# Third edge stage of a graph network: plain f32 products over pairs of tiles in place of high and low halves

## The diff under test

In the third edge stage all values stay f32: the high and low copies, with the operations of ScalarE, VectorE and GpSimd that make them, are gone. Two tiles are handled together. Their attributes (2 x 64 columns) are turned by one transpose, and the attribute weights are laid out block-diagonally over the 128 rows, so that one 512-column matmul makes the gate's inputs of both tiles. Relu, sigmoid, gate sum and message work on 512 columns, and one operation makes four one-hot tiles. The bias row of W2 stays fp32r, now 128 rows by 512 columns. `onehot` becomes an f32 buffer for all stages. The numbers of waits and the depth of buffers change with it.

```diff
-MS = 4
-SUM_LAG = 4
-LOW_LAG = 5
+SUM_LAG = 3
-        weh, wel = sb("weh", [P, 2 * D], R32), sb("wel", [P, 2 * D], R32)
-        w2h, w2l = sb("w2h", [P, KC, D], R32), sb("w2l", [P, KC, D], R32)
+        w1e = sb("w1e", [P, 2, D])
+        wge = sb("wge", [P, 2, D])
+        w2s = sb("w2s", [P, KC, D])
         bpg = sb("bpg", [P, 2 * D])
         b2w = sb("b2w", [64, D])
-        b2h = sb("b2h", [64, D], R32)
-        ones_r = sb("ones_r", [64, P], R32)
+        b2h = sb("b2h", [P, 2, D], R32)
+        ones_r = sb("ones_r", [P, P], R32)
...
-        onehot = sb("onehot", [P, U, P], R32)
+        onehot = sb("onehot", [P, U, P])
...
+        attrT = sb("attrT", [P, 2, 2, P])
+        HT = sb("HT", [P, 2, 2 * D])
+        gs = sb("gs", [P, 2, 2 * D])
+        msg = st
...
             for h in range(2):
-                for k, w in enumerate((w1, wg)):
-                    load("parts", st[h * DE:(h + 1) * DE, 0, k * D:(k + 1) * D], w[D:D + DE, :])
-            load("parts", st[:, 1, :].rearrange("p (c o) -> p c o", c=KC), w2.rearrange("(c p) o -> p c o", p=P))
+                for to, w in ((w1e, w1), (wge, wg)):
+                    load("parts", to[h * DE:(h + 1) * DE, h, :], w[D:D + DE, :])
+            load("parts", w2s[:, :, :], w2.rearrange("(c p) o -> p c o", p=P))
...
-            def message_low(c, jj):
-
-                T, m = c * BODY + jj, jj % MS
-                pool.wait_ge(e["mh"], T + 1)
-                pool.wait_ge(done[2], T + 1 + BODY - MS)
-                nc.gpsimd.tensor_tensor(ml[:, m, :], msg[:, m, :], mh[:, m, :].bitcast(F32), ALU.subtract)\
-                    .then_inc(e["ml"], 1)
...
-            def part(raw_ap, high, low):
-                ch.step(V.tensor_copy(high, raw_ap))
-                ch.wait()
-                ch.step(V.tensor_tensor(low, raw_ap, high.bitcast(F32), ALU.subtract))
-
-            part(st[:, 0, :], weh[:, :], wel[:, :])
-            part(st[:, 1, :].rearrange("p (c o) -> p c o", c=KC), w2h[:, :, :], w2l[:, :, :])
...
-            def attr_low(c, jj):
-
-                T, o = c * BODY + jj, jj % 2
-                dve.wait_ge(e["atc"], T + 1)
-                V.tensor_tensor(attrT[DE:P, o, :], ps[0][0:DE, 0:P], attrT[0:DE, o, :].bitcast(F32), ALU.subtract)\
-                    .then_inc(e["atl"], 1)
-
-            def hidden_low(c, jj):
-
-                T, o = c * BODY + jj, jj % 2
-                dve.wait_ge(e["relu"], T + 1)
-                V.scalar_tensor_tensor(out=HTl[:, o, :, :].rearrange("p c n -> p (c n)"), in0=ps[1 + o][:, 0:D],
-                                       scalar=0.0, in1=HTh[:, o, :, :].rearrange("p c n -> p (c n)").bitcast(F32),
-                                       op0=ALU.max, op1=ALU.subtract).then_inc(e["htl"], 1)
-
-            def gate_sum(c, jj):
-
-                T, o = c * BODY + jj, jj % 2
-                dve.wait_ge(e["gp"], T + 3)
-                dve.wait_ge(e["sig"], T + 1)
-                V.tensor_tensor(gs[:, o, :], ps[3 + o][:, 0:D], G[:, jj % U, D:2 * D], ALU.add).then_inc(e["gs"], 1)
-
-            def message(c, jj):
-
-                T, o = c * BODY + jj, jj % 2
-                dve.wait_ge(e["sig"], T + 3)
-                dve.wait_ge(e["core"], T + 3)
-                dve.wait_ge(e["ml"], T + 1)
-                V.tensor_tensor(msg[:, jj % MS, :], ps[5 + o][:, 0:D], sg[:, o, :], ALU.mult).then_inc(e["msg"], 1)
-
-            def edge2_turn(c, first=False, last=False):
+            def hot_quad(c, i):
+
+                par, h = i * CH // U, i * CH % U
+                dve.wait_ge(rec_in[i], c * PER[2] + (BEFORE[2] + PER[2]))
+                if h == 0:
+                    dve.wait_ge(rec_in[i + 1], c * PER[2] + (BEFORE[2] + PER[2]))
+                    dst_of = rec[:, par * U * RW:(par + 1) * U * RW].bitcast(F32).rearrange("p (t w) -> p t w", w=RW)[:, :, 2]
+                    V.tensor_tensor(local[:, par, :], dst_of, node0[:, bass.ds(c * BODY + par * U, U)], ALU.subtract)\
+                        .then_inc(located, 1)
+                    dve.wait_ge(located, c * 2 + (par + 1 + TURNS * 2))
+                V.tensor_tensor(onehot[:, h:h + CH, :], lane[:, :].unsqueeze(1).broadcast_to([P, CH, P]),
+                                local[:, par, h:h + CH].unsqueeze(2).broadcast_to([P, CH, P]), ALU.is_equal)\
+                    .then_inc(hot[2], 1)
+
+            def gate_sum(c, p):
+
+                o, a = p % 2, 2 * p % U
+                dve.wait_ge(e["gp"], c * PAIRS + (p + 5))
+                dve.wait_ge(e["sig"], c * PAIRS + (p + 1))
+                V.tensor_tensor(gs[:, o, :].rearrange("p (t n) -> p t n", t=2),
+                                ps[2 + o][:, :].rearrange("p (t n) -> p t n", t=2), G[:, a:a + 2, D:2 * D], ALU.add)\
+                    .then_inc(e["gs"], 1)
+
+            def message(c, p):
+
+                o = p % 2
+                dve.wait_ge(e["sig"], c * PAIRS + (p + 3))
+                dve.wait_ge(e["core"], c * PAIRS + (p + 3))
+                dve.wait_ge(summed[2], c * PAIRS + (p + 1))
+                V.tensor_tensor(msg[:, o, :], ps[4 + o][:, :], sg2[:, o, :], ALU.mult).then_inc(e["msg"], 1)
+
+            def add_pair(c, p):
+
+                dve.wait_ge(summed[2], c * PAIRS + (p + 3))
+                for t in range(2):
+                    j = (2 * p + t) % BODY
+                    b = dve.snap(blk_regs[j], min_val=0, max_val=USED - 1)
+                    dve.wait_ge(done[2], c * BODY + (2 * p + t + BODY))
+                    a = acc_(b)
+                    V.tensor_tensor(a, a, ps[7][:, t * D:(t + 1) * D], ALU.add).then_inc(done[2], 1)
+
+            def edge2_turn(c, first=False):
 
                 if first:
                     load_blocks(0, c)
-                for j in range(BODY):
-                    if j == SUM_LAG and not first:
-                        load_blocks(0, c)
-                    make_hot(2, c * BODY + j, j, c)
-                    if not (last and j == BODY - 1):
-                        attr_low(c, j + 1)
-                    hidden_low(c, j)
-                    gate_sum(c, j)
-                    if not first or j >= 1:
-                        message(c, j - 1)
-                    if not first or j >= SUM_LAG:
-                        add_tile(2, c * BODY + (j - SUM_LAG), (j - SUM_LAG) % BODY, D, ps[7])
+                for p in range(PAIRS):
+                    if not first or p >= SUM_LAG:
+                        if p == SUM_LAG and not first:
+                            load_blocks(0, c)
+                        add_pair(c, p - SUM_LAG)
+                    if p % 2 == 0:
+                        hot_quad(c, p // 2)
+                    gate_sum(c, p)
+                    if not first or p >= 1:
+                        message(c, p - 1)
...
-            def attr_high(T, jj):
-
-                act.wait_ge(e["at"], T + 1)
-                act.wait_ge(e["gp"], T + 1)
-                A.activation(attrT[0:DE, jj % 2, :], ps[0][0:DE, 0:P], ACT.Copy).then_inc(e["atc"], 1)
-
-            def message_high(T, jj):
-
-                act.wait_ge(e["msg"], T + 3)
-                act.wait_ge(done[2], T + 1 + BODY - MS)
-                A.activation(mh[:, jj % MS, :], msg[:, jj % MS, :], ACT.Copy).then_inc(e["mh"], 1)
-
-            def gate_of(T, jj):
-                act.wait_ge(e["gs"], T + 1 + U)
-                act.wait_ge(e["msg"], T + 1)
-                A.activation(sg[:, jj % 2, :], gs[:, jj % 2, :], ACT.Sigmoid).then_inc(e["sig"], 1)
-
-            def act_step(T, j, first=False, last=False):
-                if not last:
-                    attr_high(T + 1, j + 1)
-                act.wait_ge(e["ht"], T + 1)
-                act.wait_ge(e["core"], T + 1)
-                A.activation(HTh[:, j % 2, :, :], ps[1 + j % 2][:, 0:D].rearrange("p (c n) -> p c n", c=KC), ACT.Relu)\
-                    .then_inc(e["relu"], 1)
-                if not first or j >= 1:
-                    gate_of(T - 1, j - 1)
-                if not first or j >= 2:
-                    message_high(T - 2, j - 2)
+            def attr_turned(c, i):
+
+                act.wait_ge(e["at"], c * RING + (i + 1))
+                act.wait_ge(e["gp"], c * PAIRS + (2 * i + 2))
+                A.activation(attrT[:, i % 2, :, :].rearrange("p t n -> p (t n)"), ps[6][:, 0:2 * P], ACT.Copy)\
+                    .then_inc(e["atc"], 1)
+
+            def hidden(c, p):
+
+                act.wait_ge(e["ht"], c * PAIRS + (p + 1))
+                act.wait_ge(e["core"], c * PAIRS + (p + 1))
+                A.activation(HT[:, p % 2, :], ps[p % 2][:, :], ACT.Relu).then_inc(e["relu"], 1)
+
+            def gate_of(c, p):
+                act.wait_ge(e["gs"], c * PAIRS + (p + 1 + U // 2))
+                act.wait_ge(e["msg"], c * PAIRS + (p + 1))
+                A.activation(sg2[:, p % 2, :], gs[:, p % 2, :], ACT.Sigmoid).then_inc(e["sig"], 1)
+
+            def act_turn(c, last=False):
+                for p in range(PAIRS):
```

(223 more changed lines are left out.)

## The computation

```python
# src, dst: 100,000 edges; edge_attr: 64 values per edge; x: 6,250 x 256
ei = jnp.concatenate([x[src], edge_attr], axis=-1)      # 100,000 x 320
core = jnp.maximum(ei @ W1 + b1, 0.0) @ W2 + b2         # W1 320x256, W2 256x256
gate = jax.nn.sigmoid(ei @ Wg + bg)                     # Wg 320x256
msg = gate * core
agg = jax.ops.segment_sum(msg, dst, num_segments=x.shape[0])
```

## The kernel as it stood

| what | value |
|---|---|
| time, median of three runs | 8392.98 us |
| profiled execution, span | 8388.8 us |
| TensorE busy over the span | 5935.1 us (71%) |
| VectorE busy over the span | 4873.8 us (58%) |
| GpSimd busy over the span | 5646.8 us (67%) |
| ScalarE busy over the span | 1589.4 us (19%) |
| 4600 to 5600 us: mean granted TensorE clock | 1.00 of full |
| 6000 to 6200 us (the next edge stage): the same | 0.72 of full |

### One profiled run, no edit

One profiled execution on the slowest core, in us unless ns is written; L12 is line 12 of the kernel. 1 busy time (PEld: TensorE's weight loads), 2 busy tenths in 40 slices (PEclk: granted clock), 3 DMA queues, 4 the chain that ended last, 5 costly groups with the idle time before them and its releaser, 6 DMA issues.

```text
span 8388.8 us, 140131 instructions
## 1 busy us (share of the span) xinstructions
PE 5935.1 (71%) x24740; PEld 3871.8 (46%) x24740; DVE 4873.8 (58%) x13638; ACT 1589.4 (19%) x4697; POOL 5646.8 (67%) x5880
## 2 busy tenths in 40 slices
PE   5999006666635776769999999995566664766662
PEld 2444003333323333338888888884333333333332
DVE  8500005555534555558888888888555556555548
ACT  3544000000010000025555555552000001000002
POOL 0577777777787777717777777775677772777771
PEclk9999557767676766679999999997677767677666
DMA  5454014444513333334444444442333332333341
GB/s 159 148 157 139 3 19 107 107 107 107 96 34 92 106 106 106 106 88 123 124 124 124 123 124 124 124 123 62 116 106 106 106 106 52 106 106 106 106 99 62
DMA packets 805723, 867.91 MB, mean 103 GB/s; under 512 B 580461, under 2 KB 625859, under 8 KB 792759
## 3 DMA queue, kind: packets, MB, share of 16 engines
q0 software_dynamic: 251904, 656.71, 29.6%
q1 hardware_dynamic: 532180, 99.36, 6.4%
q10 hardware_dynamic: 21600, 111.42, 3.4%
HBM read 713.40 MB, written 151.47 MB: 103 GB/s over the span
## 4 chain that ended last, share of the span: by engine, by line
PE 47%; issue 15%; POOL 13%; DMA 12%; DVE 7%; DVEq 5%; SPq 1%; POOLq 0%; ACT 0%; ACTq 0%
PE ps L1287 21%; POOL r_src L469 11%; PE ps L1361 7%; PE ps L1370 3%; PE ps L1362 3%; DMA arena<-t_h,rec 3%; DMA arena<-t_x,rec 3%; DVEq L755 3%; PE ps L1344 2%; DMA arena<-t_y,rec 2%; DMA arena<-t_rel,rec 2%; PE ps L1346 2%; DVE acc L782 2%; POOL arena L493 2%; PE ps L1350 2%
## 5 line engine op out<-in xcount | busy, mean ns | idle before, releaser
L1287 PE MATMUL ps<-arena,onehot 128*128 128x256 f32 (+1 forms) x4992 | 2195.8, 570 | 1295.7 <-DVE onehot L775 435.1
L782 DVE TENSOR_TENSOR acc<-acc,ps 128x256 f32 (+1 forms) x4160 | 1752.4, 421 | 1767.7 <-PE ps L1287 1634.9
L1287 PEld LDWEIGHTS ps<-arena,onehot 128*128 128x128 f32 x4992 | 1166.5, 268 | 2324.0 <-issue 1493.8
L469 POOL DMA_INDIRECT r_src<-scat x800 | 953.1, 1191 | 505.5 <-issue 501.8
L1287 PE MATMUL ps<-arena,early 128*128 128x256 f32 x1664 | 711.2, 558 | 768.2 <-DMA arena<-t_rel,rec 565.3
L493 POOL DMA_INDIRECT arena<-t_pg,rec x832 | 798.6, 960 | 269.4 <-DMA rec<-r_dst 108.6
L775 DVE TENSOR_SCALAR onehot<-lane,rec 128x128 fp32r<-128x128 f32 x2496 | 769.1, 324 | 355.3 <-issue 233.2
L493 POOL DMA_INDIRECT arena<-t_rel,rec x832 | 789.5, 949 | 268.1 <-issue 174.0
L493 POOL DMA_INDIRECT arena<-t_h,rec x832 | 787.9, 947 | 266.1 <-issue 159.9
L493 POOL DMA_INDIRECT arena<-t_y,rec x832 | 788.2, 947 | 258.2 <-issue 159.1
L493 POOL DMA_INDIRECT arena<-t_x,rec x832 | 788.0, 947 | 258.3 <-issue 162.3
(11 more groups left out here) (161 smaller groups left out, 10322.6 us busy)
## 6 DMA issues: line engine op xcount, KB each, us to landing
t_rel<-arena ACTq DMA_DIRECT2D x100, 1024.0 KB, 4.1
rec<-r_dst SPq DMA_DIRECT2D x1664, 3.0 KB
early<-in_edge_attr SPq DMA_DIRECT2D x832, 32.0 KB
arena<-t_rel,rec POOLq DMA_INDIRECT x832, 2.8
arena<-t_h,rec POOLq DMA_INDIRECT x832, 2.7
arena<-t_pg,rec POOLq DMA_INDIRECT x832, 3.4
arena<-t_x,rec POOLq DMA_INDIRECT x832, 2.7
arena<-t_y,rec POOLq DMA_INDIRECT x832, 2.7
```

The costliest lines, as they stand in the source:

```text
L469: pool.indirect_dma_start(out=(r_dst, r_src)[k], in_=r, in_offset=None, out_offset=bass.IndirectOffsetOnAxis(ap=r[:, rw - 1:rw], axis=0))\
L782: V.tensor_tensor(a, a, bank[:, 0:width], ALU.add).then_inc(done[L], 1)
L1287: T_.matmul(ps[j % 4][:, 0:width], rows_of, G[:, j % U, 0:width], start=True, stop=True).then_inc(summed[L], 1)
```

## On the chip

The kernel now needs 1.5% more time.

The changed kernel takes 8516.84 us, median of four runs (8515.02 to 8518.47), against 8391.19 us for the kernel before in its own four runs: a ratio of 1.0151, 95% interval 1.0136 to 1.0165, or 126 us more. The profiled execution has a span of 8516.7 us.

What follows compares the result with a forecast made beforehand. The prediction took TensorE to bound the third edge stage: its products sum to 4.97 us per pair, 5.05 with losses, against 4.80 before, about 100 us more over 416 pairs, so 8,490 us, range 8,410 to 8,590.

Steps and rivals of the forecast that it cites:

- TensorE bounds the stage: Third edge stage: TensorE is busy all the time at full clock, 2.40 us per tile, about 2,000 us for 832 tiles.
- The copies and remainders lie off the path: Third edge stage: removing work of VectorE, GpSimd and ScalarE (863, 704, 525 of 1,000 us) saves nothing unless TensorE waited for it.
- Plain f32 at four times the fp32r price per column: TensorE, third edge stage: a 512-column f32 matmul takes 0.86 us, a 256-column fp32r one 0.11 us.
- The sum: TensorE's work for a pair of tiles in the third edge stage: 4.97 us, 5.05 with small losses, against 4.80 before.
- the hidden layer's: Third edge stage, per pair: four transposes with their 128-column f32 products, 0.3 us each as before, 1.2 us together.
- Waits in the old tile's time: Third edge stage before the change: possible waits in a tile's 2.40 us that would vanish, helping a pair reach 4.72 us.
- The other side: Third edge stage: better overlap and vanished waits make a pair 4.72 us, the kernel 8,360 us; chance of faster 0.12.

## Afterwards

### Why the prediction was right, and what it did not see

**The outcome, 126 us slower, is the difference of two large amounts.** Plain f32 products cost TensorE about 450 us more than the two or three fp32r products in whose place they stand, and the rest of the rewrite gives about 325 us back, most of it by a detail: the W2 bias product comes once per pair and no longer once per tile, and it has 128 rows and no longer 64, like the products around it. This is shown by runs on one chip, where the kernel before took 8402 us and the changed kernel, by its ratio, stands at 8528: the changed kernel with its products in fp32r again, each repeated to the old number (the remainders themselves left out), took 8076.7 us; the kernel before with only the bias product widened to 128 rows took 8123.9 us; the changed kernel with that product back at 64 rows took 8690.4 us. The 126 us are 1.5%, clear of the noise (1.36 to 1.65%) but small: whoever counts less than 2% as the same has that outcome here, and the forecast gave it 0.07.

TensorE's time for two tiles in the third edge stage, from the chain of waits of each kernel (what held up what, in order of time), in us:

| part | before | before, bias in 128 rows | after | after, in fp32r |
|---|---|---|---|---|
| attribute transposes | 0.22 | 0.22 | 0.11 | 0.17 |
| hidden layer: transposes and attribute products | 1.18 | 1.20 | 1.32 | 1.20 |
| gate | 0.56 | 0.57 | 0.86 | 0.52 |
| W2 bias | 0.62 | 0.24 | 0.23 | 0.23 |
| W2 | 1.36 | 1.42 | 1.73 | 1.41 |
| sum by target | 0.86 | 0.47 | 0.86 | 0.47 |
| together | 4.80 | 4.12 | 5.11 | 4.00 |

**TensorE bounds the stage: right.** It was busy for all of 1000 us before and after, at full clock, and the chain of waits held its instructions alone. Splitting the gate sum and the message of the changed kernel on VectorE into two halves each left the time at 8527.0 us, against 8528.

**The copies and remainders lie off the path: right.** Between 4600 and 5600 us VectorE fell from 863 to 502 us, ScalarE from 525 to 277, GpSimd from 704 to 368, and none of it came back as time.

**Plain f32 at four times the fp32r price per column: nearly, 3.7 times.** An f32 product of 256 columns is two instructions of 0.215 us each (W2: 1.73 us for eight), an fp32r one takes 0.118 us (1.41 us for twelve), so 0.43 stands against 0.118. The forecast's sum did not suffer, since it took the f32 price from f32 rows. The Trainium skill says, on the page "FP8 and Floating Point Precision", section "TensorE Precision Notes", that true FP32 makes four passes through the array; the ratio here, 3.7, comes near that. Against three fp32r products W2 loses 0.32 us per pair; against two, the gate loses 0.34 and the sum 0.39.

**The sum: right to 3%, with one term too small.** The forecast summed 4.97 us for a pair, allowed 0.08 for losses and called 5.05 us, 100 us more in all; a pair took 5.11 to 5.12 us. The term that was mis-sized is the hidden layer's: a transpose with its 128-column attribute product was priced at 0.30 us as before, and took 0.33, because the two f32 instructions cost 0.22 together where the two fp32r ones cost 0.17 to 0.18. Four of these are 0.12 us per pair, most of the 0.14 that the sum lacked. The measured 8517 us lies 27 us above the forecast 8490.

**What it did not see.** The forecast compared a sum of clean prices for the new pair with the old pair's measured time, and took the old time as TensorE's work at fp32r prices. By its own prices the old pair would have been 0.2 for two attribute transposes, 1.2 for four transposes with their products and 0.11 for each of 22 more products, 3.82 us in all, an estimate, against the 4.80 measured. The old time held about 0.4 us per tile of something else: the 64-row bias product and the product behind it took 0.31 and 0.32 us instead of 0.12 each. The number is not luck, since the old time was measured and the new sum was nearly right; but why the loss is small stands nowhere in it. The forecast for the time came out because the new sum priced its 128-row bias at 0.23 us, which it was, but it did not know that this product was what kept the loss small. "Waits in the old tile's time" appeared in it as a doubt; they were not waits for results, since widening the rows alone removed them. The same change with the bias left in 64 rows cost 288 us against the kernel before (8690.4 against 8402.1), more than the upper end of the forecast's range.

**The other side, a pair in 4.72 us through better overlap: did not happen.** A pair took 5.12 us. The f32 instructions came at 0.215 us for 256 columns, 0.43 us for 512 and 0.11 us for 128, in proportion to their columns, and the four transposes with their products took 1.32 us, more than the 1.2 forecast.

### What to carry to other kernels

Before a busy TensorE is taken at its word, lay the starts of its instructions side by side and look for the products that cost more than their columns; here one 64-row product among 128-row ones hid some 280 us in an engine that was "100% busy". When a split into fp32r halves is replaced by plain f32, count the price: two or three fp32r products go, and one comes that cost 3.7 times as much as each of them here; the relief of VectorE, ScalarE and GpSimd was worth nothing here, where TensorE was the bound. A rewrite that does several things at once should be priced part by part, since most of the gain here sat in a part that had nothing to do with its theme, and widening that product alone, with the old precision, took the kernel before from 8402 to 8124 us.

### What the runs showed of the hardware that was not expected

A change of the number of weight rows, from 128 to 64 and back, cost about 0.19 us each way here. In the kernel before, weight loads of 128 rows took 0.19 us each but followed one another at 0.11 us, and the load that went to 64 rows, and the one that came back to 128, each started 0.31 us after the load ahead of it. In the changed kernel, whose bias product has 512 columns, the step to 64 rows and back added 0.19 us to the product itself and 0.19 us to those behind it. That the loads do not overlap with the matmul ahead of them when the rows change is the reading that fits these starts; the runs show the cost and that the rows cause it. It is not a matter of small weights as such: the attribute transposes of the kernel before load 128 rows by 64 columns and took 0.11 us.

On the Trainium skill's page "TensorE: Matmul & The Clock Gate", the section "Why this matters for your kernels" has a single matmul with 32 rows at the same time as one with 128. No run here has 32 rows; a product with 64 rows among 128-row ones took 0.31 us against 0.12 us for the same 256 columns, though its weight load by itself was no longer, 0.18 against 0.19 us. The section "The mechanism" on that page of the Trainium skill says that weight loads overlap with running matmuls only when the row groups differ. As it stands that does not fit this case: loads of 0.19 us over the same 128 rows came every 0.11 to 0.12 us, so they did overlap, and it was the load over 64 of these rows that lay open. Loads over wholly separate rows do not occur here.

VectorE's busy time was no hard floor either: it was 2.08 us per tile in the kernel before (690.5 us for 332 tiles) and 1.95 us (751.3 us for 385) with the bias product in 128 rows. Its operations did not get shorter: added up line by line they make 755.4 us before and 874.0 us there, 2.28 and 2.27 us per tile. These sums are more than the busy time, so the records of operations that follow one another overlap, and busy time counts the overlap once. In the kernel before VectorE stood idle for 64.8 of 800 us ahead of the message and of the addition to the accumulator, in the other for none; without these gaps more of its operations overlapped.
